# Score matmuls of a gated cross-attention that contract over 64 rows instead of 128

## The diff under test

A score matmul reads only the 64 rows that belong to the pair of heads it computes, instead of 128 rows of which the others are zero in the queries. The maxima's matmuls (`s1`) visit the heads in the order 0, 2, 1, 3. A tile of the transposed scores (`s2`) is two matmuls of 256 columns, one for each pair of heads, in the two banks of `pB`, instead of one of 512 columns. The exponential reads and writes with the columns of both banks, and the columns of `probs` that `weigh` reads move with them. `s1_rest` stays as it was.

```diff
+PAIR_ROWS, PAIR_COLS = 2 * ROWS, 2 * PART
...
-    chunks = [("s1", i, h, c) for c in range(len(CHUNKS) - 1) for h in range(GH)]
+    chunks = [("s1", i, h, c) for c in range(len(CHUNKS) - 1) for h in (0, 2, 1, 3)]
...
+        def pair_rows(n):
+
+            return slice(n * PAIR_ROWS, (n + 1) * PAIR_ROWS)
...
-                    act.activation(probs[(i * PAIRS + p) % 3][0:kr, 0:m * BANK], banks[0:kr, 0:m * BANK],
-                                   ACT.Exp, scale=HD ** -0.5).then_inc(b_done, 1)
+                    dst, src = (b[0:kr, :].rearrange("p (n c) -> p n c", n=GH // 2)[:, :, 0:m * PAIR_COLS]
+                                for b in (probs[(i * PAIRS + p) % 3], banks))
+                    act.activation(dst, src, ACT.Exp, scale=HD ** -0.5).then_inc(b_done, 1)
...
-                    mm(bank[:, 0:w], qst[:, g, h, cols], kst[:, g, c0:c0 + w], start=True, stop=True).then_inc(a_full, 1)
+
+                    rows = pair_rows(h // 2)
+                    mm(bank[:, 0:w], qst[rows, g, h, cols], kst[rows, g, c0:c0 + w], start=True, stop=True).then_inc(a_full, 1)
...
-                        last = mm(banks[0:kr, k * BANK:(k + 1) * BANK], kst[:, g, t * PART:t * PART + kr],
-                                  qst[:, g, :, cols], start=True, stop=True)
+                        for n in range(GH // 2):
+
+                            o, rows = n * BANK + k * PAIR_COLS, pair_rows(n)
+                            last = mm(banks[0:kr, o:o + PAIR_COLS], kst[rows, g, t * PART:t * PART + kr],
+                                      qst[rows, g, 2 * n:2 * n + 2, cols], start=True, stop=True)
...
-                            o = k * BANK + h * PART
+                            o = h // 2 * BANK + k * PAIR_COLS + h % 2 * PART
```

## The computation

```python
qh = _split_heads(q @ Wq + bq)          # 16 heads of 8 channels, 256 queries
kh = _split_heads(k @ Wk + bk)          # 1601 keys
vh = _split_heads(v @ Wv + bv)
attn = jnp.einsum('bhnc,bhmc->bhnm', qh, kh) / math.sqrt(c_per_head)
attn = jax.nn.softmax(attn, axis=-1)
out = jnp.einsum('bhnm,bhmc->bhnc', attn, vh)
...
x = x + jnp.tanh(g_xattn[0]) * _L0_xattn_ref(_layernorm(x, axis=-1), ctx_1024, ctx_1024, ...)
```

## Baseline

| | |
|---|---|
| time, median of 3 | 206.8 us (206.28 to 208.64) |
| span of the profiled execution, slowest core | 203.8 us (cores: 200.7 to 203.8) |
| TensorE matmul busy | 175.0 us (86%) |
| VectorE busy | 153.6 us (75%) |
| ScalarE busy | 124.3 us (61%) |
| GpSimd busy | 102.8 us (50%) |
| L667, maxima's score matmuls | 96, 383 ns each, 35.6 us |
| L685, transposed score matmuls | 104, 388 ns each, 32.4 us |
| L539, exponentials | 56, 963 ns each, 53.6 us |
| 50 to 60 us: TensorE, VectorE, ScalarE busy | 9.65, 8.06, 7.17 of 10 us |

### Its profile

How to read it: one execution, slowest core, us unless ns; L and a number is a source line. 1 busy time by engine, 2 the same in 40 slices (tenths; PEclk the granted TensorE clock), 3 DMA queues, 4 the chain that set the end, 5 groups by cost and what they waited for, 6 DMA issues and landing times.

```text
span 203.8 us, 5303 instructions; the slowest of 8 cores (200.7 to 203.8 us)
## 1 busy us (share of the span) xinstructions
PE 175.0 (86%) x2112; PEld 110.8 (54%) x2112; DVE 153.6 (75%) x377; ACT 124.3 (61%) x279; POOL 102.8 (50%) x86
## 2 busy tenths in 40 slices
PE   7479988889999999999993998889499869969994
PEld 4136553334343434434331458778378739959883
DVE  2655888689797979897897455788978689389785
ACT  2146346676867677768771699658437225776980
POOL 2500008999999995079999002836311110382270
PEclk9999999999999999999999799999999996999999
DMA  5912489839943442000000000000000000000000
GB/s 92 277 60 65 117 209 283 326 112 302 324 164 104 154 154 79 31 3 0 3 2 0 3 0 3 2 3 5 0 0 3 2 0 3 0 0 3 3 14 16
DMA packets 4984, 14.89 MB, mean 73 GB/s; under 512 B 1024, under 2 KB 1968, under 8 KB 4928
## 3 DMA queue, kind: packets, MB, share of 16 engines
q1 hardware_dynamic: 4816, 13.92, 22.4%
q0 software_dynamic: 144, 0.64, 1.1%
HBM read 12.40 MB, written 0.13 MB: 61 GB/s over the span
## 4 chain that ended last, share of the span: by engine, by line
PE 47%; DVE 12%; ACT 10%; issue 9%; SPq 8%; DMA 7%; POOL 5%; POOLq 0%; DVEq 0%; ACTq 0%
PE pO L699 10%; PE pB L685 10%; PE pA L667 8%; SPq L376 6%; POOL probs L470 5%; DMA qst<-sc 5%; PE pB L727 4%; PE pA L745 3%; ACT qst L522 3%; DMA ctxT<-in_ctxT 3%; PE pO L788 3%; ACT probs L539 3%; DVE probs L960 2%; PE pA L769 2%; SPq L382 2%
## 5 line engine op out<-in xcount | busy, mean ns | idle before, releaser
L913 DVE TENSOR_REDUCE mxp<-pA 128x1 f32<-128x512 f32 x96 | 64.0, 689 | 15.2 <-PE pA L667 14.3
L539 ACT ACTIVATE probs<-pB 128x1024 f32<-128x1024 f32 (+1 forms) x56 | 53.6, 963 | 27.2 <-PE pB L685 26.1
L470 POOL TENSOR_SCALAR probs<-staging 128x512 f16<-128x512 f32 x33 | 24.6, 749 | 47.0 <-ACT staging L549 45.1
L549 ACT ACTIVATE staging<-pB,rest 128x128 f32<-128x128 f32 x132 | 36.3, 399 | 16.1 <-PE pB L727 16.0
L667 PE MATMUL pA<-kst,qst 128*128 128x512 f16 x96 | 35.6, 383 | 1.6 <-DMA qst<-sc 1.0
L685 PE MATMUL pB<-qst,kst 128*128 128x512 f16 (+1 forms) x104 | 32.4, 388 | 3.5 <-ACT qst L522 3.5
L699 PE MATMUL pO<-probs,vst 128*9 128x128 f32 (+1 forms) x832 | 33.4, 275 | 0.4 <-ACT probs L539 0.3
L745 PE MATMUL pA<-w2hi,probs 128*128 128x128 f16 (+1 forms) x264 | 27.0, 218 | 2.4 <-DVE probs L960 1.6
L699 PEld LDWEIGHTS pO<-probs,vst 128*9 128x9 f32 (+1 forms) x832 | 17.1, 90 | 21.8 <-issue 12.9
L960 DVE SCALAR_TENSOR_TENSOR probs<-staging,probs 128x512 f16<-128x512 f32 x33 | 23.7, 721 | 3.2 <-POOL probs L470 3.0
L727 PE MATMUL pB<-y16hi,w1hi 128*128 128x128 f16 x132 | 23.7, 219 | 0.8 <-ACT staging L549 0.8
(11 more groups left out here) (157 smaller groups left out, 276.1 us busy)
## 6 DMA issues: line engine op xcount, KB each, us to landing
staging<-in_w_split SPq DMA_DIRECT2D x9, 768.0 KB, 7.4
sc<-in_side SPq DMA_DIRECT2D x2, 800.5 KB, 7.6
ctxT<-in_ctxT SPq DMA_DIRECT2D x3, 256.0 KB, 6.5
qst<-sc SPq DMA_DIRECT2D x12, 64.0 KB, 4.3
kst<-khi SPq DMA_DIRECT2D x6, 100.1 KB, 7.9
staging<-in_w_split SPq DMA_DIRECT2D x1, 528.0 KB, 9.9
staging<-in_w_split SPq DMA_DIRECT2D x1, 516.0 KB, 3.7
staging<-in_w_split SPq DMA_DIRECT2D x1, 512.0 KB, 3.5
```

The lines of the kernel that those rows point to most:

```text
L470: pool.tensor_scalar(hid16[k][0], hid[k], HID_SCALE[l], 0.0, ALU.mult, ALU.add).then_inc(hid_hi, 1)
L539: act.activation(probs[(i * PAIRS + p) % 3][0:kr, 0:m * BANK], banks[0:kr, 0:m * BANK], ACT.Exp, scale=HD ** -0.5).then_inc(b_done, 1)
L549: last = act.activation(hid[(n - 1) % HIDS][:, cols], bank[:, cols], ACT.Silu if l == 0 else ACT.Gelu, scale=UNSCALE, bias=rb1[:, c:c + 1] ...
L913: v.reduce_max(mxp[i % 2][:, h, c:c + 1], bank[:, 0:CHUNKS[c][1]], axis=AX.X).then_inc(a_done, 1)
```

## Forecast, written ahead of the run

TensorE was taken to bound the kernel from 40 to about 107 us; 1.0 us a unit over six units took 6.0 us from 206.8, giving 200.8 us, range 197.5 to 206.0.

## On the chip

Change in run time: -2.7%.

The changed kernel takes 201.66 us (median of 4 runs, 200.87 to 203.12); the kernel before, measured with it, 207.33 us (median of 4). The ratio is 0.9727 with a 95% interval of 0.9674 to 0.978: 5.7 us faster.

The account below looks back on a forecast made before the run.

Parts of the forecast that it names:

- The bound: From 40 to about 107 us the chain of waits runs almost wholly on TensorE; a unit takes 10.86 us.
- Side by side: Transposed score matmuls on different row halves overlap: 0.43 to 0.22 us a step, taken as 0.26 for extra weight loads.
- I expect nothing from them: Maxima's matmuls, still 512 columns, stand beside transposed scores on the same half or weighting on all rows: no gain.
- The transposed scores alone in halves: Pairs of 256 columns on different row halves, 0.26 for 0.43 us over 6.5 steps: 1.1 us a unit.
- The sum: 1.0 us a unit over six units between query wait and end of the seventh's feeding: 6.0 us off 206.8.
- The last unit: It waits for the layer norm and router and gives little.
- VectorE as the next limit: VectorE barely allows the gain: about 8.8 us busy against a 9.8 us unit; 0.1 taken off for its waits.
- The count of steps: The transposed scores' gain is taken over 6.5 steps a unit, giving 1.1 us a unit.
- the wait that was named: Before 40.3 us the chain waits for staged queries, so a faster TensorE gains nothing there.

## Review

### Why the prediction was right in the sum and wrong in its terms

The main cause of the 5.7 us is shown: score matmuls on different halves of the rows run side by side, and since all large score matmuls of a step are now of that kind, the step got no further change of shape. A step on TensorE, that is weighting, a maximum's score matmul, the transposed scores of two tiles of keys and another maximum's matmul, fell from 1.53 to 1.10 us, and a unit from 10.87 to 9.56 us. With all transposed score matmuls put on one half of the rows and nothing else changed, the step was 1.31 us.

- The bound. That TensorE binds from 40 to 107 us was right: the chain of waits ran mostly through it, and the units gave the gain.
- Side by side. That matmuls on different rows overlap was right, and the transposed scores went from 0.43 to 0.21 us (forecast 0.26).
- The maxima's matmuls. "I expect nothing from them" was the step that failed. The forecast treated TensorE as a queue in which a matmul waits for the one ahead; but the halves act as two streams, and the maximum's matmuls ahead and behind fill the half that would stand idle. With them back on all rows the kernel took 208.07 us, ratio 1.0007, and the step was 1.53 us again; with their heads in the old order, so that both fell on the same half, the step was 1.30 us. Running them beside the rest is 0.20 of the step's 0.43 us.
- The price of changing shape. The forecast had none. A passage between matmuls on all rows and on a half, or between the scores and weighting, costs 0.11 us. The transposed scores alone in halves, which the forecast priced at 1.1 us a unit, brought 0.14 (10.73 for 10.87 us); the maxima's matmuls alone in halves made the kernel 3.6% slower (215.87 us). In the Trainium skill, "TensorEngine Tiling (Array Packing)", Key Properties, it says that changing the tiling mode, unlike changing the tile, drains the engine; by the 0.11 us a change, the traces agree.
- The sum. 1.0 us a unit over six units was forecast, for 6.0 us; 5.7 came. The unit gave 1.31 us, and from the second to the eighth unit's turned maximum the slowest core took 59.36 us for 65.72, 6.4 us less. Five of those six intervals gave 1.3 us each. The one with the projection gave nothing on that core (11.53 for 11.20 us). There three steps have a matmul on all rows in their midst and gained nothing, and VectorE adds the projection to the input, for which TensorE waits. This operation took 0.35 us on every core before; after it took 0.35 us on two cores and 0.63 to 1.93 us on the other six. The units now come to it sooner, while GpSimd is still in a subtraction of 3.11 us (its lines stand in the last section). The last unit gave little, as forecast (14.9 for 15.1 us, measured to the table load).
- VectorE as the next limit was wrong. With its reductions cut from 686 to 421 ns the unit stayed at 9.56 us. With exponentials of 567 ns in place of 1.02 us it fell to 9.00 us: ScalarE holds 0.56 us of it, most of that around the boundary between units, where an exponential, the turn and placing of the maximum and another exponential follow one another before weighting can go on.
- The count of steps was wrong. The forecast takes the same gain 6.5 times a unit. Of the seven stretches between weightings, one fell by the full 0.43 us and one by 0.34; the one that waits for the maximum's placing fell by 0.41, the one with a turning matmul on all rows in its midst took 1.67 us for 1.63, and the other three changed by -0.17, -0.10 and +0.10 us. That luck made the sum: the step's gain was forecast at 0.17 us and was 0.43, and the unit gained three times that, 1.31 us, and not six and a half times.
- Before 40 us nothing was gained, as forecast, though not by the wait that was named. In the changed kernel the chain doesn't pass through the queries' transfer; on the slowest core TensorE worked there at half the clock from about 33 to 36 us (below).

### What to carry to other kernels

Matmuls that contract over half the rows are no shorter; in these runs they paid when the neighbour in the queue was on the other half, and then the columns of the longer half set the time. Convert all matmuls between two full-row ones or none: each passage between shapes cost 0.11 us, as much as half of a 512-column matmul, and of this change one part alone gave a unit 0.14 us (10.73 for 10.87 us) and the other made it 1.04 us longer. A single full-row matmul in the midst of a step cost the step its whole gain (1.67 us, 1.63 before); moving it beside the weighting, which is full-row too, wasn't tried. Count the steps that are really of the kind that gets shorter, one by one, before multiplying. And when the step of the engine that binds gets shorter, ask what other engines will hold, and what they will now do at the same time: here the exponentials held 0.56 us of a unit, and VectorE, with its higher busy share, held nothing.

### What the runs showed that was not expected

A faster first engine moved VectorE's work under GpSimd's. The timelines of GpSimd and of VectorE in the changed kernel, slowest core (start us, us, engine, line, what):

```profile
76.06 3.11 POOL L462 TENSOR_TENSOR w1lo<-staging,w1hi 128x1536 f16<-128x1536 f32 x1
```

```profile
77.47 0.29 DVE L953 TENSOR_TENSOR oproj<-pA,rest 128x128 f32<-128x128 f32 x1
77.80 1.52 DVE L955 SCALAR_TENSOR_TENSOR xres<-oproj,tgate,xin 128x128 f32<-128x128 f32 x1
```

The second VectorE operation reads two operands beside a scalar, and it ended at 79.32 us, 0.15 us after GpSimd's at 79.17. So it was on all six cores where it took 0.63 to 1.93 us: it began within the subtraction and ended 0.15 us after it. On the two others none was under way, and it took 0.35 us. In the kernel before it came at 80.0 to 83.1 us and took 0.35 us on all cores; on the slowest GpSimd had ended its subtraction at 78.98 us. The Trainium skill, "SBUF — State Buffer", Summary: rules for kernel authors, has the rule: a VectorE operation with two SBUF inputs and a GpSimd operation that reads SBUF block one another, whichever came second. The trace agrees. What it costs can be read across the cores: the unit took 10.78 us where the operation took 0.35 or 0.63 us, 11.25 and 11.27 us where it took 1.24 and 1.26, 11.53 where it took 1.52, and 11.94 where it took 1.93. That is 0.75 us on the slowest core. No run moved the two apart, so their cost to the kernel's time isn't isolated.

Matmuls on different halves don't keep the program's order of starts: a maximum's matmul, the last of the six in the program, starts at 56.95 us and one that stands ahead of it in the program at 57.05. The Trainium skill says otherwise in "TensorE: Matmul & The Clock Gate", Part 3, What overlaps and what doesn't: matmuls start and end strictly in the program's order. For the starts the measurement decides against it, and the sums agree: in order, the six matmuls would take 0.213 + 2 x 0.107 + 0.213 = 0.64 us, and the step of 1.10 us has room for 0.43. The signals, however, did keep the order. The program's fourth transposed matmul starts at 56.84 us, ahead of two that stand before it, and its signal came at 57.34 us, 0.50 us after its own start and 0.29 us after that of the last of the four; where it was the last to start, as at 58.25 us, its signal came after 0.29 us. So the one signal on a tile's last matmul was still enough for ScalarE.

The clock fell where it hadn't before. Windows of the changed kernel (us, busy us of TensorE, its loads, VectorE, ScalarE, GpSimd, then granted clock, DMA share, GB/s):

```profile
30.00:32.00 2.00, 0.76 (x3) 0.23 (x2) 1.97 (x5) 1.07 (x4) 0.60 (x1) 1.00 0.86 235
32.00:34.00 2.00, 1.49 (x23) 0.91 (x27) 1.36 (x4) 1.52 (x2) 1.92 (x2) 0.79 1.01 273
34.00:36.00 2.00, 2.00 (x30) 0.93 (x26) 1.41 (x3) 0.81 (x2) 1.92 (x2) 0.50 0.93 326
```

In the kernel before TensorE was busy for 0.77 and 1.97 us of the same two first windows, and the granted clock stayed 1.00 throughout. In the changed kernel it was busy for 1.49 us of the second, and its level went from 2.4 to 1.2 GHz; so it did on all eight cores between 31 and 35 us, and before the change on none. With the transposed scores on one half the low level held from 34 to 54 us on three cores, though TensorE is busy throughout by the records. Why it fell and why it held there, and what it cost the changed kernel in all, was not isolated.
